# A graph layer with max over edges: x joins the own product in PSUM, and eight groups instead of four are normalized between the maxima

## The diff under test

After the two matmuls of the own product, a third per column of nodes adds x itself (xT times the identity, float32), so the stored own part is own + b + x. The sum step then makes y from M and that part at once, instead of M first and y in a second addition, and the finite test looks at y. Eight groups are finished between the maxima instead of four, with a step each 4 pairs instead of 6. The function that folds a fixed block, one block at a time, is not in the diff.

```diff
-    FINISH_EARLY = 4
+    FINISH_EARLY = 8
     FINISH_SLOTS = 4
-    FINISH_GAP = 6
+    FINISH_GAP = 4
...
-                dve.tensor_tensor(m, m, a, ALU.add).then_inc(s_sum, 1)
+                dve.tensor_tensor(y[0:HI, 0:w], m, a, ALU.add).then_inc(s_sum, 1)
                 dve.wait_ge(s_sum, at)
-                mark(dve.tensor_scalar(size[0:HI, 0:w], m.bitcast(I32), 0x7FFFFFFF, None, ALU.bitwise_and))
-                dve.tensor_tensor(y[0:HI, 0:w], m, xs, ALU.add).then_inc(s_y, 1)
-                settle()
+                chain(dve.tensor_scalar(size[0:HI, 0:w], y[0:HI, 0:w].bitcast(I32), 0x7FFFFFFF, None, ALU.bitwise_and))
                 dve.tensor_scalar(finite[0:HI, 0:w], size[0:HI, 0:w].bitcast(F32), F32_MAX, None, ALU.is_lt
                                   ).then_inc(s_finite, 1)
                 dve.wait_ge(s_finite, at)
-                dve.wait_ge(s_y, at)
                 chain(dve.copy_predicated(xs, finite[0:HI, 0:w], y[0:HI, 0:w]))
...
                 for l in range(l0, l1):
                     mm = pe.matmul(p_turn[0:HI, (l - l0) * D:(l - l0 + 1) * D], xT[:, l, :], wdT,
+                                   start=False, stop=False, skip_group_check=True)
+                for l in range(l0, l1):
+                    mm = pe.matmul(p_turn[0:HI, (l - l0) * D:(l - l0 + 1) * D], xT[:, l, :], ident[:, :],
                                    start=False, stop=True, skip_group_check=True)
                 mm.then_inc(s_pown, 1)
```

More of the change, by code:

```diff
@@ L371, in build @@
         s_sum = sem("s_sum")
-        s_y = sem("s_y")
         s_finite = sem("s_finite")
```

## What the kernel has to compute

```python
x_i, x_j = x[dst], x[src]                       # 206,250 edges, 6250 nodes, 128 channels
msg = concatenate([x_i, x_j - x_i], -1) @ W.T + b
out = segment_max(msg, dst, num_segments=6250)
out = where(isfinite(out), out, 0.0)
x = x + out
x = (x - mean(x)) / sqrt(var(x) + 1e-5)         # over the 128 channels of a row
```

## Baseline

| what | value |
|---|---|
| median of 3 runs | 929.66 us (928.94 to 930.91) |
| the profiled execution's own time | 929.13 us |
| its span in the profile | 927.6 us |
| VectorE busy | 792.9 us (85%) |
| TensorE busy | 698.0 us (75%) |
| GpSimd busy | 644.7 us (70%) |
| ScalarE busy | 532.5 us (57%) |
| mean granted TensorE clock | 0.91 |

### One profiled run, no edit

The page is one execution under the profiler, slowest core; times in us unless marked ns, Lnnn a source line. Parts: engine busy times, 40 slices in busy tenths (PEclk is TensorE's granted clock), DMA queues, the critical chain, the costliest instruction groups (busy, mean ns, idle before and its releaser), DMA issues. The chain is left out here.

```text
span 927.6 us, 12097 instructions
## 1 busy us (share of the span) xinstructions
PE 698.0 (75%) x3143; PEld 337.9 (36%) x3143; DVE 792.9 (85%) x1490; ACT 532.5 (57%) x892; POOL 644.7 (70%) x648
## 2 busy tenths in 40 slices
PE   3748899971888767667677989989989989897400
PEld 3634444430434323223233434343433434345300
DVE  5899599976999999999899898888788887885596
ACT  1992566640655654544544767667677767685324
POOL 7567777727777778777676777777777777777500
PEclk9875799995999998999899999999999999998855
DMA  8733222111122112211111333334313231332123
GB/s 244 195 75 72 49 62 72 48 51 51 43 54 58 49 45 46 53 45 43 48 43 40 98 110 110 97 122 143 95 52 84 54 86 54 85 85 54 44 79 116
DMA packets 38712, 70.86 MB, mean 76 GB/s; under 512 B 12298, under 2 KB 20537, under 8 KB 38506
## 3 DMA queue, kind: packets, MB, share of 16 engines
q0 software_dynamic: 19824, 38.82, 16.4%
q1 hardware_dynamic: 18821, 31.24, 11.3%
HBM read 52.28 MB, written 18.56 MB: 76 GB/s over the span
## 5 line engine op out<-in xcount | busy, mean ns | idle before, releaser
L1318 ACT ACTIVATE mid<-p_dot,code_bias 126x500 bf16<-126x500 f32 (+1 forms) x650 | 429.0, 662 | 315.3 <-PE p_dot L1490 313.6
L1504 PE MATMUL p_ring<-mid,parts_sb 126*128 126x500 bf16 (+1 forms) x1950 | 518.4, 376 | 114.9 <-DVE mid L854 104.7
L1194 POOL DMA_INDIRECT mid<-table,stage x400 | 413.8, 1035 | 143.9 <-issue 119.2
L854 DVE TENSOR_TENSOR mid<-mid,p_ring 128x1000 f32<-128x1000 f32 (+1 forms) x377 | 363.7, 979 | 74.6 <-PE p_ring L1504 63.7
L1504 PEld LDWEIGHTS p_ring<-mid,parts_sb 126*128 126x128 bf16 x1950 | 157.8, 99 | 376.1 <-ACT mid L1318 213.8
L1490 PE MATMUL p_dot<-mid,code_w 126*126 126x500 bf16 (+3 forms) x650 | 244.0, 376 | 0.0
L1194 POOL DMA_INDIRECT mid<-table,list_key x112 | 110.7, 989 | 39.0 <-issue 32.9
L1490 PEld LDWEIGHTS p_dot<-mid,code_w 126*126 126x126 bf16 (+1 forms) x650 | 91.5, 141 | 66.3 <-issue 3.7
L779 DVE TENSOR_TENSOR mid<-mid 125x512 f32<-125x512 f32 x100 | 55.8, 558 | 23.9 <-DMA mid<-table,stage 22.1
L1181 POOL DMA_INDIRECT keys_sb<-keys_dram,pos_i x50 | 48.7, 974 | 30.8 <-issue 14.0
L1194 POOL DMA_INDIRECT mid<-history,end_idx x50 | 49.5, 990 | 15.2 <-issue 15.2
(11 more groups left out here) (236 smaller groups left out, 495.6 us busy)
## 6 DMA issues: line engine op xcount, KB each, us to landing
history<-mid SPq DMA_DIRECT2D x14, 512.0 KB
mid<-table,stage POOLq DMA_INDIRECT x400, 2.5
own<-mid SPq DMA_DIRECT2D x12, 250.0 KB
big<-in_x_dram SPq DMA_DIRECT2D x12, 224.0 KB
big<-own SPq DMA_DIRECT2D x12, 224.0 KB
out_dram<-M SPq DMA_DIRECT2D x12, 224.0 KB
big<-in_x_dram SPq DMA_DIRECT2D x3, 672.0 KB
table<-M SPq DMA_DIRECT2D x3, 672.0 KB
```

What stands on the lines that cost most here:

```text
L854: ins = dve.tensor_tensor(a, a, rows_of, ALU.max)
L1194: pool.indirect_dma_start(out=rows[k % RING][:, u, :], out_offset=None, in_=source, in_offset=bass.IndirectOffsetOnAxis(ap=index, axis=0)) ...
L1318: act.activation(hot[n % 4][0:CODES, 0:w], p_dot[n % 2][0:CODES, 0:w], ACT.Relu, bias=code_bias[0:CODES, 0:1]).then_inc(s_hot, 1)
L1504: mm = pe.matmul(p_ring[:, n % PICKS, 0:w], parts[m][0:CODES, LO - 1 - t, :], hot[n % 4][0:CODES, 0:w], start=(m == 0), stop=(m == 2))
```

## A guess before measuring

The prediction took VectorE alone to bound the time after the last maximum and to be nearly full from the first tile until 500 us; -20.1 + 1 + 10.3 + 4 = -4.8 us gave 924.9 us, range 918 to 932 us.

## Timing with the edit

The edit saved 1.4% of the run time.

The changed kernel takes 914.5 us, the median of four executions (912.89, 913.85, 915.15 and 924.78), where the kernel before takes 929.58 us (928.94 to 930.91): ratio over the single executions 0.9864, 95% interval 0.9836 to 0.9892; the quotient of the two medians is 0.9838. The prediction was 924.9 us in a range of 918 to 932, so the change gave about three times what was forecast. The profiled execution took 912.89 us, its span is 911.2 us.

The account below looks back on a forecast made before the run.

Parts of the forecast that it names:

- The end: After the last maximum, VectorE alone bounds; four groups moved away and a shorter addition make it 20.1 us shorter.
- Between the maxima: VectorE gains four groups of about 3.7 us there; its slack swallows most of the added work, leaving 1 us.
- about 110 us: Between the maxima, about 110 us of the chain behind VectorE's wait for gathered rows are gathers on GpSimd.
- The later eight own products: Between picks, each gains 1.14 us on TensorE; VectorE's other work hides about half, leaving 4 us.
- The early five own products: Before the first turn_bits, added matmuls cost 5 x 2.07 = 10.3 us on TensorE, which goes through to the end.
- a wait for the first tile that hides the products: At the start, VectorE's wait at the first tile would hide the early products, giving near 915 us.

## Review

### Why the prediction was wrong: the early products did not cost their 10.3 us

The main cause of the measured outcome is the end of the kernel. Behind the last maximum VectorE alone sets the time, and four of its nine groups of columns moved to a stage in which they cost nothing that shows above the scatter. That end went from 46.1 to 27.2 us, 18.9 us shorter; the rest of the kernel became 2.5 us longer, and the traced span fell by 16.4 us. With FINISH_EARLY and FINISH_GAP alone changed, the kernel took 914.89 us, as good as the whole change with 914.5 us. With x in PSUM and the shorter sum step alone it took 930.23 us beside 929.87 us before, a ratio of 1.0017 (0.9989 to 1.0044).

The prediction was a sum of four terms, -20.1 + 1 + 10.3 + 4 = -4.8 us. Step by step:

- The end, 4 groups of 4.34 us and one addition of 0.60 us less in the 4.5 groups that stay, forecast at -20.1 us: measured -18.9 us. The mechanism held. VectorE's own work there fell by 19.5 us (39.05 to 19.59 us). Without its second addition a group takes 3.86 instead of 4.34 us, which is 0.48 and not 0.60 us, since the last instruction of the finite test takes 0.44 us of the chain instead of 0.35. The other half a us is the last ScalarE and DMA work, 7.0 us before and 7.6 after; over all eight traces it is 6.9 to 8.7 us.
- Between the maxima, forecast at +1 us because VectorE has slack there: 0.0 us in the two traces (636.1 us from the end of the second group of maxima to that of the last, before and after). The traces scatter too much in this stretch to tell 0 from 1: with FINISH_EARLY and FINISH_GAP alone changed it is 639.2 us, and with the same constants and matmuls of zeros in the pauses of the start it is 635.7 us. What the short sum step is worth in it is not shown. The prediction leaned on "about 110 us" of gathers on GpSimd in the chain; by the profile, gathers are 69.5% of the chain from 765 to 880 us before, some 80 us, and 28.8% of it after.
- The later eight own products, forecast at +4 us: +5.6 us between the traces of before and after, and 3.8 us by the medians when their added matmuls are left out (910.7 against 914.5 us). All eight are 7.8 us, at 1.04 us each and half of that for the last, which has two columns. The first three cost 3.1 us, their full price; of the others a part was hidden.
- The early five own products, forecast at +10.3 us: this is the step that failed. VectorE's first use of tiles that TensorE had picked came 3.1 us earlier, at 103.1 instead of 106.2 us. The forecast took the 2.07 us of a product from the kernel before and carried it over, so it carried over that stretch's clock, 0.50 of full. In the kernel after, the clock rose to full at about 76 us, behind the products of the first group; from then on the bias matmul took 1.12 us instead of 2.07 and the product 1.14 instead of 2.07, so all three parts together (3.3 us) were shorter than the two parts before (4.1 us). The gain stopped at 92.65 us, where TensorE had to wait for VectorE's bits. How large it is hangs on the trace compared with: in the four kernels without x in the early products, that first use came at 104.4 to 106.6 us, and in the three with x and a high clock at 102.2 to 103.8 us.

Even at the low clock the term was too large. With x in PSUM alone, the profiled execution kept 0.50 from 75 to 92 us and took 939.24 us, while six of ten executions took 927.66 to 930.42 us. In its trace the new products follow the old ones without a pause, at 1.7 us for a group (6.44 us from one group to the next, against 4.74 before): 8.5 us for five, not 10.3. The first picked tiles were used at 113.5 us, 7.3 us later than before.

The clock probably explains the scatter of the times too. Of the changed kernel's executions three took 912.89 to 915.15 us and one 924.78 us, the time that was forecast. It has no trace, but its mean granted clock over the whole span is 0.910 against 0.918 to 0.928 of the others, which fits an execution in which the clock stayed low at the start. That is not proof: with x in PSUM alone these means are 0.902 to 0.913 in the long executions and 0.911 to 0.920 in the short ones. If it is so, the forecast described the rarer of two cases and gave no room to the common one. That this one execution took the time that was forecast does not make the sum right: its terms were off by 1 to 3 us each, in both directions, and this cancels in part. The prediction had also named a wait for the first tile that hides the products, "near 915 us", as the way to a lower time. The time fits, the reason does not: that wait shrank from 11.2 to 7.2 us.

That the added matmuls have to do with the clock is borne out by eight traces, four kernels on either side. With x in the early five products it was 0.95, 0.99, 0.98 and once 0.50 from 75 to 92 us; without it, 0.50 four times of four. With x, 7 of 22 executions are long, and without it none of 34 undisturbed ones; but the times alone do not tell the clock, as without x a low clock makes no execution long. So the case rests on eight traces, and chance is unlikely but not excluded. Taking the added work out of the five early products alone gave a trace at the low clock and 915.79 us: less work, and no less time. What exactly lifts the clock is open. Filling TensorE's pauses with matmuls of zeros, without x, made it busy for 16.80 of 17 us, and the clock stayed at 0.50.

The Trainium skill, "TensorE: Matmul & The Clock Gate", section on the HAM clock gate, has the low clock as the default which activity releases, and says that the same kernel can differ from run to run in how long it runs at the low clock. The traces with x in the early products agree with that: in three the clock rose during or just behind the products of the first group, and in the fourth it was still at 0.50 at 100 us. The same section gives the full clock to an engine that is busy for long enough; the trace with TensorE's pauses filled with zeros, busy for 19.80 of the 20 us from 75 to 95 us with the clock at 0.50, does not agree, and the measurement decides.

### What to carry to other kernels

A duration read from a stretch at half clock is not the price of more work in that stretch: look at the granted clock beside it, and make two sums, one for each clock, since the work that is added may itself move the clock. Work that stands alone on one engine behind the last stage is worth moving into a stage in which that engine still waits; that was the whole gain here, and two constants gave it. When a part of a change is neutral by its median, look at the single executions: here a neutral median (930.23 us beside 929.87) hid two clusters 9 us apart and a mean of 933.2 us.

### What the runs showed of the hardware

- More work took less time: the five early own products ended at 91.19 us with 20 more matrix products among them, and at 93.81 us without, from starts at 70.42 and 70.85 us. The granted clock from 75 to 92 us was 0.95 in the first case and 0.50 in the second.
- A TensorE that the profile shows busy for 16.80 of 17 us, and for 19.80 of 20 us, was granted 0.50 throughout; one busy for 13.43 of 17 us was granted 0.95. Busy time by itself did not tell the clock.
- Two kernels with the same instructions up to that point had both levels in their traces, 0.50 and 0.95, and the first picked tiles were used 10.4 us apart. One of the two kernels has times in two clusters with 9 us between them.
